# The output-channel mix of a spectral layer in four 64x64 parts of the array

### Which function is being tuned?

```python
def _L0_conv_ref(x, weight, fc_w, fc_b):
    x_ft = jnp.fft.rfftn(x, axes=(-2, -1))
    blk = jnp.einsum('bimn,hiomn->bhomn', x_ft[:, :, :32, :32], weight)   # mix
    out_ft = zeros.at[:, :, :32, :32].set(blk)
    xr = jnp.fft.irfftn(out_ft, s=(64, 64), axes=(-2, -1))                # i1, i2
    return jnp.einsum('bchw,oc->bohw', xr, fc_w) + fc_b                   # fc
...
x = x + _L0_conv_ref(_gn(x), ...)
x = x + _L1_conv_ref(_gn(x), ...)    # attention over 16 kernels, then a 3x3 convolution
```

### What does the change do?

Each 128x128 product of `fc` becomes products of 64 rows by 64 columns of the array: partitions 0 to 63 of `mixed` with the upper left block of `fc_diag`, partitions 64 to 127 with the lower right one (`rows`), and one image at a time, whose 64 modes fill one half of the output partitions (`x`). The zero 64x64 blocks of `fc_diag` are no longer used. A step has 32 matmuls of 64 columns where it had 8 of 128. The two row halves write the two banks of the slot. `fc_done` rises once a step where it rose after each bank. ScalarE copies the bank of row half 0 and VectorE that of row half 1, still in two copies of 128x256 each, with other strides.

```diff
-        def turned(n, half, kk):
-            g, k = n // 2, 2 * (n % 2) + kk
-            dst = r_modes[:, g].rearrange("p o y (nq nl) -> p y nq o nl", nq=4)[:, :, :, :, 2 * k + half]
-            c0 = 512 * half + 256 * kk
-            return dst, slot[slot_of["fc", n]][:, c0:c0 + 256].rearrange("p (y q o) -> p y q o", y=2, q=4)
+        def turned(n, rows, y):
+            g, nl = n // 2, 4 * (n % 2)
+            dst = r_modes[:, g, :, y].rearrange("p o (nq nl) -> p nl nq o", nq=4)[:, nl:nl + 4, 2 * rows:2 * rows + 2]
+            bank = slot[slot_of["fc", n]][:, 512 * rows:512 * rows + 512]
+            return dst, bank.rearrange("p (nl y q o) -> p nl y q o", nl=4, y=2, q=2)[:, :, y]
...
-                act.wait_ge(fc_done, 2 * n + 1)
-                for kk in range(2):
-                    act.activation(*turned(n, 0, kk), ACT.Copy).then_inc(r_act, 1)
+                act.wait_ge(fc_done, n + 1)
+                for y in range(2):
+                    act.activation(*turned(n, 0, y), ACT.Copy).then_inc(r_act, 1)
...
-                v.wait_ge(fc_done, 2 * n + 2)
-                for kk in range(2):
-                    nc.vector.tensor_copy(*turned(n, 1, kk)).then_inc(r_dve, 1)
+                v.wait_ge(fc_done, n + 1)
+                for y in range(2):
+                    nc.vector.tensor_copy(*turned(n, 1, y)).then_inc(r_dve, 1)
...
-                g, k0 = n // 2, 2 * (n % 2)
+                g = n // 2
                 ps = take_slot(pe, ("fc", n))
-                for half in range(2):
-                    for kk in range(2):
-                        for x in range(2):
-                            bb, c0 = 2 * g + x, 512 * half + 256 * kk + 128 * x
-                            last = pe.matmul(ps[:, c0:c0 + 128],
-                                             mixed[:, 2 * (k0 + kk) + half, 2 * bb:2 * bb + 2].rearrange("p b m g -> p (b m g)"),
-                                             fc_diag[:], start=True, stop=True)
-                    last.then_inc(fc_done, 1)
+                for nl in range(4):
+                    for y in range(2):
+                        for rows in range(2):
+                            at, ks = 512 * rows + 128 * nl + 64 * y, slice(64 * rows, 64 * rows + 64)
+                            for x in range(2):
+                                b = 4 * g + 2 * y + x
+                                last = pe.matmul(ps[64 * x:64 * x + 64, at:at + 64],
+                                                 mixed[ks, 4 * (n % 2) + nl, b].rearrange("p m g -> p (m g)"),
+                                                 fc_diag[ks, ks], start=True, stop=True)
+                last.then_inc(fc_done, 1)
```

### What does the profiler show before the change?

One profiled execution on the slowest core, in us unless ns is written; L12 is line 12 of the kernel. 1 busy time (PEld: TensorE's weight loads), 2 busy tenths in 40 slices (PEclk: granted clock), 3 DMA queues, 4 the chain that ended last, 5 costly groups with the idle time before them and its releaser, 6 DMA issues.

```text
span 133.3 us, 3890 instructions
## 1 busy us (share of the span) xinstructions
PE 120.8 (91%) x1608; PEld 95.2 (71%) x1608; DVE 88.2 (66%) x195; ACT 70.8 (53%) x143; POOL 55.3 (41%) x46
## 2 busy tenths in 40 slices
PE   0799999999999899999999959969999999999950
PEld 0799999999999789999999859953332524344530
DVE  0089798599996835534577686999965799733240
ACT  0589657378963546333177645836998349402200
POOL 7995000049999999999602910512500000000000
PEclk9999999999999999999999999999999999999997
DMA  3999999990000059990007979779989988594567
GB/s 113 267 304 406 409 404 403 407 377 11 5 5 10 0 184 257 420 391 21 0 0 152 170 145 188 188 176 176 210 165 183 205 191 191 121 203 108 117 139 148
DMA packets 41809, 25.24 MB, mean 189 GB/s; under 512 B 34752, under 2 KB 35008, under 8 KB 41792
## 3 DMA queue, kind: packets, MB, share of 16 engines
q1 hardware_dynamic: 40704, 24.73, 67.2%
q10 hardware_dynamic: 1088, 0.26, 1.1%
HBM read 14.50 MB, written 4.19 MB: 140 GB/s over the span
## 4 chain that ended last, share of the span: by engine, by line
PE 88%; DVE 4%; issue 3%; DMA 2%; SPq 0%; DVEq 0%
PE slot L1055 27%; PE slot L888 12%; PE slot L968 11%; PE slot L983 9%; PE slot L909 8%; PE slot L943 7%; PE slot L957 6%; PE aggp L1013 3%; DMA x_buf<-x_cols 2%; PE aggp L909 1%; PE small L909 1%; DVE kern L787 1%; PE small L994 1%; DVE conv_w L806 1%; PE small L1005 0%
## 5 line engine op out<-in xcount | busy, mean ns | idle before, releaser
L1055 PE MATMUL slot<-w_buf,conv_w 128*32 128x512 f32 (+1 forms) x136 | 30.3, 577 | 0.0
L1055 PE MATMUL slot<-y_buf,conv_w 128*32 128x512 f32 (+1 forms) x136 | 30.0, 578 | 0.0
L888 PE MATMUL slot<-cst,x_buf 128*128 128x128 f32 x128 | 17.1, 298 | 4.2 <-DMA x_buf<-x_cols 4.2
L1055 PEld LDWEIGHTS slot<-w_buf,conv_w 128*32 128x32 f32 x136 | 11.0, 109 | 13.4 <-issue 13.0
L888 PEld LDWEIGHTS slot<-cst,x_buf 128*128 128x128 f32 x128 | 16.6, 214 | 4.2 <-issue 4.2
L450 POOL TENSOR_TENSOR x_buf<-y_buf 128x1024 f32<-128x1024 f32 x4 | 9.6, 2414 | 19.9 <-DVE y_buf L716 19.9
L828 DVE TENSOR_TENSOR bd_buf<-slot,q_buf 128x512 f32<-128x512 f32 (+1 forms) x17 | 10.8, 663 | 9.1 <-PE slot L1055 8.3
L983 PE MATMUL slot<-cst,t_buf 128*128 128x128 f32 x128 | 15.5, 278 | 1.4 <-issue 1.4
L983 PEld LDWEIGHTS slot<-cst,t_buf 128*128 128x128 f32 x128 | 14.7, 192 | 2.0 <-issue 1.8
L621 DVE TENSOR_REDUCE row_sq<-q_buf 128x16 f32<-128x1024 f32 (+1 forms) x9 | 9.8, 1094 | 7.5 <-ACT q_buf L467 7.3
L968 PE MATMUL slot<-cst,r_buf 128*64 128x128 f32 x256 | 14.6, 274 | 0.0
(11 more groups left out here) (125 smaller groups left out, 222.3 us busy)
## 6 DMA issues: line engine op xcount, KB each, us to landing
x_buf<-x_cols SPq DMA_DIRECT2D x16, 256.0 KB, 6.1
w_buf<-w_modes SPq DMA_DIRECT2D x16, 256.0 KB, 8.4
x_buf<-x_rows SPq DMA_DIRECT2D x8, 512.0 KB, 7.7
w_buf<-y_buf SPq DMA_DIRECT2D x16, 256.0 KB, 5.5
out<-bd_buf SPq DMA_DIRECT2D x28, 128.0 KB, 2.8
t_buf<-dft_w SPq DMA_DIRECT2D x4, 288.0 KB, 9.2
t_buf<-x_buf SPq DMA_DIRECT2D x8, 128.0 KB, 2.9
r_buf<-x_buf SPq DMA_DIRECT2D x8, 128.0 KB, 3.7
```

The lines of the kernel that those rows point to most:

```text
L888: last = pe.matmul(ps[:, col:col + 128], x_part(k)[:, 4 * j + i].rearrange("p q w -> p (q w)"), const("fwd_h"), start=True, stop=True)
L1055: last = pe.matmul(ps[32 * j:32 * j + 32, 32 * u0:32 * u1], cw[r][:, b, k, :], src, start=(k == terms[0][0]), stop=(k == terms[-1][0]))
```

### How fast was the old version?

| | us |
|---|---|
| median of 3 runs | 135.95 |
| lowest, highest | 134.97, 136.24 |
| the profiled execution: span | 133.3 |
| PE busy in it (share of the span) | 120.8 (91%) |
| DVE, ACT, POOL busy | 88.2, 70.8, 55.3 |

### Faster or slower?

New time over old: 1.0361, so slower.

| | before | after |
|---|---|---|
| median of 4 runs, us | 135.46 | 140.1 |
| lowest, highest, us | 134.31, 136.24 | 139.28, 141.03 |
| ratio, 95% interval | | 1.0361 (1.0273 to 1.0449) |
| span of the profiled execution, us | 133.3 | 139.2 |

A forecast was written before the change was run, and what follows sets the result against it. The prediction took TensorE to bound the kernel where the change acts, with `fc` whole in the chain of waits. `fc` falling from 7.38 to 5.0 us gave 135.95 - 2.4 = 133.5 us, range 132.5 to 135.9 us.

The forecast's parts named there:

- The four parts work side by side at 18 ns a pair: In `fc`: four 64x64 parts overlap like four column parts in `mix`; 256 pairs take 4.6 us, 2.8 us less.
- So `fc` lasts 5.0 us: `fc` put at 5.0 us in place of 7.38, allowing some loss over 4.6 us; a saving of 2.4 us.
- The row loads don't hinder, because their data is there in time: Row loads, issued before `fc`, end near 60 us, before the first `i2` result is added at about 61 us.
- The copies don't eat the gain, and what is lost or won ahead of `i1` reaches the end: Copies need 1.08 us a step against TensorE's 1.15 to 1.25; nearly all of 2.4 us reaches the end.
- The way to the slower side: row halves that don't overlap, 36 ns a pair: In `fc`: only two column halves work at once, `fc` 9.2 us, kernel 137.8 us; slower by over 1%: chance 0.10.

### Why was the prediction wrong?

The prediction was 133.5 us, 2.4 us faster; measured were 140.1 us, 3.6% slower. **The main cause is that TensorE ran out of instructions.** Its code arrives in packets of 16 KB, each good for about 128 pairs of a weight load and a matmul. In the new `fc` 128 pairs last 2.1 us, but the packets came 4.5 us (43.1 to 47.6) and then 7.0 us (47.6 to 54.6) apart, the second while the row loads (4 MB of `x`, read again for the addition behind `i2`) filled the DMA engines. TensorE stood 1.20 us and 5.32 us inside `fc`, and the 64 pairs after the long stand and the start of `i1` ran at a granted clock of 0.50, the 1.2 GHz level, for another 2.75 us. Against these 9.3 us stand 2.96 us of work saved.

- *The four parts work side by side at 18 ns a pair.* The pace was right, and the work is shorter than assumed: 64 pairs took 1.16 us, and all 256 would take 4.42 us at full clock where 5.0 us were put in the sum. A pair of the old form took 115 ns for 128 columns (7.38 us for 64), so 64 columns would take 58 ns alone and 29 ns with two parts at once, an estimate; 18 ns means that more than two worked at once. The Trainium skill, "TensorEngine Tiling (Array Packing)", Overview, calls the 64x64 parts four independent tiles; the trace fits this, with matmuls of 218 ns that follow each other at 18 ns.
- *So `fc` lasts 5.0 us.* This is the step that failed: `fc` lasted 11.76 us, from 47.44 to 59.20. The sum took a pace that was read from 128 pairs of `mix` in 2.3 us, and gave the supply of code no time at all. Those pairs were one packet's worth of code, used right behind slower work (16 pairs in 2.05 us), in which the supply could get ahead. The trace of before held the warning: behind the third such burst TensorE stood 0.46 us at 45.27 us, marked "issue", with the DMA engines idle. With the row loads issued only after `fc`, packets came 3.6 and 3.9 us apart and `fc` took 7.14 us: two packets' time, nearly that of the old form's 7.38 us. The old form's 64 pairs needed half a packet in that time, and no stand shows in it.
- *The row loads don't hinder, because their data is there in time.* The data was; TensorE's code, which came over the same DMA engines, was not. The same two kernels with the loads moved behind `fc` show the price: the changed kernel takes 0.990 to 0.995 of the time of before (134.0 and 134.9 us in two rounds) in place of 1.036, and the kernel before shows no change (0.9986, 0.9943 to 1.0029). With the loads cut to a sixteenth, which leaves out most of the added `x`, the changed kernel is at 0.9944.
- *The copies don't eat the gain, and what is lost or won ahead of `i1` reaches the end.* Both held. The copies of a step still take 1.05 us, and of the 6.49 us by which `i2` starts later, 5.9 us are left at the end of the span.
- *The way to the slower side: row halves that don't overlap, 36 ns a pair.* The kernel did become slower, but not by this: at 18 ns a pair the halves do overlap.

The split, from the traces: the supply of code with the DMA engines otherwise idle costs 2.73 us (stands of 0.97 and 1.76 us with the row loads behind `fc`), which nearly cancels the 2.96 us. The traffic of the row loads adds 3.8 us of standing (6.52 - 2.73), and the half clock after the long stand 2.75 us. The delay lies ahead of the packet: with the loads behind `fc` each packet started about 1 us after TensorE had gone on behind a stand, and beside the loads the packet of 54.6 us came 4.8 us after TensorE had gone on at 49.80 us. From the packet to TensorE's next matmul it was no longer than otherwise (2.6 us). That the stands belong to the place in the instruction stream, and not to the 64x64 form, was shown by 256 waits added at the head of TensorE's stream, which became 127 more instructions: the stands moved ahead by 64 pairs, and one of 2.64 us fell on `i1`.

The Trainium skill, "Runtime: NRT & Kernel Launch", Instruction fetch mechanics, says that code is refilled in blocks of 16 KiB, 256 instructions, while the current one is executed; the packets of 16 KB and the stands 127 and 128 pairs apart agree. It also calls the cost of crossing into a new block "mostly hidden"; here the measurement decides otherwise, with 1.20 and 5.32 us.

What stays open: why a packet starts only about 1 us after TensorE has gone on behind the stand before, and what fills the 2.2 to 2.9 us from a packet to TensorE's next matmul (3.6 us once, with few row loads). These two make up the 3.5 to 3.9 us between packets where TensorE stood for code and little else moved. Neither was tried. That a faster supply would have given the whole 2.96 us is worked out, not shown.

### What carries over to other kernels?

Splitting matmuls into smaller parts of the array multiplies instructions; count them, and compare the time that 128 pairs take at the new pace with the spacing that the instruction packets have in the DMA view where TensorE stands for them (here 3.5 to 3.9 us); where it doesn't stand, their spacing only shows how fast the code is used. Where the stage is faster than that, the supply of code is its bound, and a burst of another stage is no evidence of a pace that lasts. Keep large loads out of such a stage: moving them behind it turned 3.6% slower into 0.5 to 1% faster here.

### What did the runs show of the hardware?

- TensorE's code supply is a limit of its own: where TensorE stood for code, 16 KB packets came 3.5 to 3.9 us apart with the DMA engines otherwise idle, and 7.0 us apart beside row loads at a DMA share of 0.99.
- A stand for code appears here as "issue", or in part behind an event that came by chance (ScalarE's copies, 51.03 to 53.02 us); the count of pairs up to it, a multiple of about 128 from one to the next, tells it from a semaphore.
- In 5.32 us without work the granted clock fell to 0.50, the 1.2 GHz level; it stayed there until about 63 us, under steady work from 57.22 us on, and was then 1.00 again. In the run with the row loads behind `fc` it stayed at 1.00 after a stand of 1.76 us. In the profile with few row loads it was 0.50 after a stand of 2.58 us.
- Row halves of the array work side by side for f32, here with each row half writing its own bank: 64 pairs of 64x64x64 took 1.16 us, 18 ns each, where 64 pairs of 128x128x128 took 7.38 us, 115 ns each.
